# Norm centring folded into weights, C of the last tokens spread by a load, and a new order of the expert stage

### What is the reference?

```python
xn = layernorm(x)                                   # (4, 1024, 128)
# inside the layer: rms norm, in-projection to u and z, causal convolution of u, dt, b, c
da, db = exp(dt[..., None] * a), (dt * u)[..., None] * b[:, :, None, :]
h = da_t * h + db_t                                 # along the tokens, for each of 16 states
y_t = einsum('bds,bs->bd', h, c_t)
y = ((y + u * d) * silu(z)) @ out_proj_w + out_proj_b
x = x + layernorm(xn + y)

xt = layernorm(x)
combine = top-2 softmax weights of xt @ Wg          # (tokens, 8)
h = relu(einsum('nd,edf->enf', xt, W1))             # 128 -> 256
y = einsum('ne,end->nd', combine, einsum('enf,efd->end', h, W2))
out = x + layernorm(y)
```

### What was edited?

C of the last 128 tokens is written to a table in device memory and read back spread over all partitions, into two buffers that are no longer in use, instead of by sixteen one-hot matmuls. The two PSUM banks of those matmuls join the expert outputs, which now have four banks. x is centred once at the start; the output weights and their bias are centred over the output columns, so r comes out of the projection with mean zero and needs no centring, and so does the sum with centred x. The mean of x is added back in `complete`. Statistics of the sum are taken after it is handed to the transposes. `WHEN` gets new places, the expert inputs before the outputs of the preceding expert, and GpSimd's pieces all come after its last product. The idle matmuls that keep TensorE's clock are 8 and 6 instead of 8 and 16.

```diff
     SKIP_AT = 12
-    KEEP = (8, 16)
+    KEEP = (8, 6)
 
     b_rows = nc.dram_tensor("b_rows", (2, states, T), F32, kind="Internal").ap()
+    c_rows = nc.dram_tensor("c_rows", (states, SUB[1]), F32, kind="Internal").ap()
...
         bcT = [sb(f"bcT{c}", T) for c in range(2)]
         dtr = sb("dtr", T)
         dtu = [sb(f"dtu{c}", W) for c in range(2)]
+        c_last = [dtu[BEFORE], u2[OWN]]
...
         g = [gates[:, H * AT[j]:H * AT[j] + SW[j]] for j in range(SUBS)]
-        r, x1, xn1T, acc = (two(n, 1) for n in ("r", "x1", "xn1T", "acc"))
-        xc, fin = r, acc
+        r, xc, xn1T, acc = (two(n, 1) for n in ("r", "xc", "xn1T", "acc"))
+        full, fin = r, acc
...
@@ -182,8 +184,8 @@
 
         G = ps("G", 3 * T)
         GB, GA = G[:, 0:T], G[:, T:3 * T]
-        EO = [GB, GA[:, 0:T]]
         CB = [GA[:, T:2 * T], ps("CB", T)[:, :]]
+        EO = [GB, GA[:, 0:T], CB[0], CB[1]]
...
+
+        def c_of(n):
+
+            if n < states:
+                return CB[n % 2][:, 0:SUB[0]]
+            q, at = divmod((n - states) * SUB[1], W)
+            return c_last[q][:, at:at + SUB[1]]
+
+        def y_takes(j):
+
+            return sum(-(-w // T) for w in SW[0:j])
+
+        def tiles_to(j):
+
+            return sum(ST[0:j])
...
 
         WHEN = {
-            "take_y": (0, 16.05), "transpose_y": (1, 16.2), "times_z": (2, 16.2), "project_out": (3, 16.4),
-            "add_x0": (4, 16.4), "rstd_r": (4.5, 16.4), "add_x": (6, 16.6), "rstd_y": (6.5, 16.6),
-            "silu_z": (1, LAST + 1), "keep_clock": (5, 6),
-            "transpose_x1": (7, 16.8), "take_xn1T": (7, 16.8), "gate": (9, 17), "rank": (10, 17), "exp_logits": (10, 17.25),
-            "weigh": (11, 17.2),
-            "expert_in": list(zip((8, 10, 12, 15, 16.3, 16.6, 16.9, 17.2), (17.4 + 0.2 * e for e in range(n_exp)))),
-            "relu": list(zip((8, 10, 12, 15, 16.3, 16.6, 16.9, 17.2), (17.4 + 0.2 * e for e in range(n_exp)))),
-            "expert_out": list(zip((11, 13.5, 16.1, 16.5, 16.7, 17.1, 17.3, 17.5), (17.7 + 0.2 * e for e in range(n_exp)))),
-            "mix": list(zip((12.5, 16.1, 16.3, 16.5, 16.7, 17.1, 17.3, 17.5), (17.7 + 0.2 * e for e in range(n_exp)))),
-            "stats_o": (17.95, 20), "rstd_o": (18, 20), "finish": (18, 20)}
+            "take_y": (0, 16.05), "transpose_y": (1, 16.2), "times_z": (1.5, 16.2), "project_out": (2, 16.4),
+            "add_x0": (3, 16.4), "rstd_r": (3.5, 16.4), "add_x": (4, 16.6), "look_y": (8, 16.65), "rstd_y": (8.5, 16.65),
+            "silu_z": (1, LAST + 1), "keep_clock": (3, 4), "complete": (17.15, 17.9),
+            "transpose_x1": (5, 16.58), "take_xn1T": (5, 16.58), "gate": (6.5, 16.7), "rank": (10, 17), "exp_logits": (12, 16.72),
+            "weigh": (13, 17.15),
+            "expert_in": list(zip((6, 7.5, 10.5, 13.5, 15.5, 16.25, 16.55, 16.75), (17.4 + 0.2 * e for e in range(n_exp)))),
+            "relu": list(zip((6, 7.5, 10.5, 13.5, 15.5, 16.25, 16.55, 16.75), (17.4 + 0.2 * e for e in range(n_exp)))),
+            "expert_out": list(zip((9, 12, 15, 16.05, 16.5, 16.6, 17.05, 17.2), (17.7 + 0.2 * e for e in range(n_exp)))),
+            "mix": list(zip((14.5, 16.1, 16.3, 16.5, 16.7, 17.1, 17.25, 17.3), (17.7 + 0.2 * e for e in range(n_exp)))),
+            "stats_o": (17.35, 20), "rstd_o": (17.4, 20), "finish": (17.5, 20)}
         ROUTE = 8
...
                     sp.dma_start(w1_sb[:, :], w1).then_inc(experts_loaded, 16)
                     sp.dma_start(w2_sb[:, :], w2).then_inc(experts_loaded, 16)
+            sp.dma_start(c_rows, bcT[OWN][C_AT:C_AT + states, AT[1]:T]).then_inc(c_stored, 16)
+            sp.wait_ge(c_stored, 16)
+            sp.wait_ge(ud_ready, H)
+            for q in range(H):
+                sp.dma_start(c_last[q][:, :], c_rows[q * states // H:(q + 1) * states // H, :].rearrange("(a s) t -> a (s t)", a=1)
+                             .to_broadcast([P, W])).then_inc(c_spread, 16)
             for j in range(SUBS):
                 sp.wait_ge(out_ready, j + 1)
                 sp.dma_start(out_v[j], tiles(fin[j][:, :])).then_inc(out_stored, 16)
...
                     pool.wait_ge(o_normed, j + 1)
-                    gp.tensor_tensor(fin[j][:, :], acc[j][:, :], x1[j][:, :], ALU.add).then_inc(out_ready, 1)
+                    pool.wait_ge(full_ready, j + 1)
+                    gp.tensor_tensor(fin[j][:, :], acc[j][:, :], full[j][:, :], ALU.add).then_inc(out_ready, 1)
...
             pool.wait_ge(rest_loaded, 16)
             pool.wait_ge(conv_done, 1)
-            gp.tensor_scalar(rest("wout"), rest("wout"), 0.25, 1.0, ALU.mult, ALU.mult)
             gp.tensor_scalar(half_bz[:, :], rest("bias_z"), 0.5, 1.0, ALU.mult, ALU.mult)
...
 
             pool.wait_ge(x0_ready, 1)
+            pool.wait_ge(out_centered, 1)
             gp.tensor_tensor(tiles(x0b[:, :]), tiles(x0b[:, :]),
...
@@ -479,8 +506,7 @@
                 gp.tensor_tensor(halves(flat_db(n))[:, :, 1:], of_sub(dtu[OWN], j),
                                  part(b_bc[:, s * T:(s + 1) * T], j).unsqueeze(1).to_broadcast([P, H, SUB[j]]),
                                  ALU.mult).then_inc(db_done, 1)
-                run(pieces, n - states - LEAD, n - states - LEAD + 1)
-            run(pieces, states - LEAD, LAST + 1)
+            run(pieces, 0, LAST + 1)
...
@@ -610,8 +636,7 @@
                 act.wait_ge(ysum_done, states * (j + 1) + j + 1)
                 for a in range(0, SW[j], T):
                     b = min(a + T, SW[j])
-                    last = ac.activation(ysb[j][:, a:b], Y[:, y_at[j] + a:y_at[j] + b], ACT.Copy)
-                last.then_inc(y_taken, 1)
+                    ac.activation(ysb[j][:, a:b], Y[:, y_at[j] + a:y_at[j] + b], ACT.Copy).then_inc(y_taken, 1)
...
 
             def transpose_y(j):
-                pe.wait_ge(y_taken, j + 1)
                 pe.wait_ge(z_taken, H)
                 if j:
                     pe.wait_ge(route, ROUTE * (j - 1) + 1)
-                for h in range(H):
-                    for t in range(ST[j]):
+                pe.wait_ge(out_centered, 1)
+                for t in range(ST[j]):
+                    pe.wait_ge(y_taken, y_takes(j) + t * inner // T + 1)
+                    for h in range(H):
                         yT = transpose(tile(yT_of(j, h), t), ysb[j][:, t * inner + h * P:t * inner + (h + 1) * P])
-                    yT.then_inc(yT_done, 1)
+                yT.then_inc(yT_done, 1)
...
             def transpose_x1(j):
-                pe.wait_ge(xc_ready, j + 1)
                 for t in range(ST[j]):
+                    pe.wait_ge(xc_ready, tiles_to(j) + t + 1)
                     xT = transpose(tile(CHAIN, t), tile(xc[j], t))
                 xT.then_inc(xn1T_done, 1)
...
                     n = n_exp * j + e
                     pe.wait_ge(relu_done, FH * (n + 1))
-                    if n >= 2:
-                        pe.wait_ge(mixed, n - 1)
+                    if n >= len(EO):
+                        pe.wait_ge(mixed, n - len(EO) + 1)
                     for t in range(ST[j]):
                         for k in range(FH):
-                            last = mm(tile(EO[n % 2], t), tile(hT[n % 2][:, k * SUB[j]:(k + 1) * SUB[j]], t),
+                            last = mm(tile(EO[n % len(EO)], t), tile(hT[n % 2][:, k * SUB[j]:(k + 1) * SUB[j]], t),
                                       w2_sb[:, (e * FH + k) * P:(e * FH + k + 1) * P], start=k == 0, stop=k == FH - 1)
...
                 j, s = divmod(n, states)
-                spread_c(n)
+                if not j:
+                    spread_c(n)
                 if j:
                     run(pieces, s, s + 1)
                 if n:
...
             def normalize(kind, i, n, dst, src, at=0, tile_done=None):
+                if i == OWN:
+                    dve.wait_ge(x_centered, 1)
                 for t in range(n):
-                    last = ve.tensor_scalar(dst(t), src(t), mv[kind][i][:, 2 * t:2 * t + 1],
-                                            rs[kind][i][:, at + t:at + t + 1], ALU.subtract, ALU.mult)
+                    scale = rs[kind][i][:, at + t:at + t + 1]
+                    if i == OWN:
+                        last = ve.tensor_scalar(dst(t), src(t), scale, 1.0, ALU.mult, ALU.mult)
+                    else:
+                        last = ve.tensor_scalar(dst(t), src(t), mv[kind][i][:, 2 * t:2 * t + 1], scale,
+                                                ALU.subtract, ALU.mult)
                     if tile_done is not None:
                         last.then_inc(tile_done, 1)
                 return last
...
             stats_x(OWN)
+            dve.wait_ge(stats_done["x"], 2)
+            for t in range(TT):
+                last = ve.tensor_scalar(tile(xt[OWN], t), tile(xt[OWN], t), mv["x"][OWN][:, 2 * t:2 * t + 1], 1.0,
+                                        ALU.subtract, ALU.mult)
+            last.then_inc(x_centered, 1)
             dve.wait_ge(zeroed, 1)
             convolve()
             normalize_x(OWN)
```

(74 more changed lines are left out.)

### What does the profiler show before the change?

How to read it: one execution, slowest core, us unless ns; L and a number is a source line. 1 busy time by engine, 2 the same in 40 slices (tenths; PEclk the granted TensorE clock), 3 DMA queues, 4 the chain that set the end, 5 groups by cost and what they waited for, 6 DMA issues and landing times.

```text
span 165.3 us, 2633 instructions; the slowest of 8 cores (163.8 to 165.3 us)
## 1 busy us (share of the span) xinstructions
PE 115.3 (70%) x502; PEld 71.1 (43%) x504; DVE 133.6 (81%) x297; ACT 94.1 (57%) x223; POOL 91.7 (55%) x92
## 2 busy tenths in 40 slices
PE   5899899926920040148668677768699989999970
PEld 1343333202200010035546446648347667878960
DVE  3669429979879899999999999996999894755642
ACT  3048485488999977864666645586008713433320
POOL 4329401399999998999866895000549000220092
PEclk9999999995555555555555555795999999999997
DMA  3810049998749854100000000000000000000002
GB/s 75 218 51 0 2 114 350 272 280 274 257 110 377 147 131 194 61 0 0 0 0 2 0 0 4 2 0 0 2 0 2 4 0 2 0 4 0 0 2 63
DMA packets 3707, 12.39 MB, mean 75 GB/s; under 512 B 326, under 2 KB 1862, under 8 KB 2668
## 3 DMA queue, kind: packets, MB, share of 16 engines
q1 hardware_dynamic: 3692, 12.23, 25.2%
HBM read 11.91 MB, written 0.33 MB: 74 GB/s over the span
## 4 chain that ended last, share of the span: by engine, by line
PE 37%; DVE 24%; issue 18%; ACT 13%; POOL 3%; DMA 2%; DVEq 1%; ACTq 1%; POOLq 0%
PE Y L685 11%; PE G L848 8%; PE HT L836 7%; DVE hc L1052 6%; DVE hs L1042 4%; ACT Y L600 3%; PE HT L731 2%; DVE db L1025 2%; PE Y L806 2%; DMA xt<-x_before 2%; PE G L769 2%; POOL db L460 1%; DVE early L973 1%; PE G L760 1%; ACT G L600 1%
## 5 line engine op out<-in xcount | busy, mean ns | idle before, releaser
L685 PE MATMUL Y<-fw,hc 128*128 128x128 f32 x128 | 28.5, 371 | 14.9 <-DVE hc L1052 14.8
L685 PEld LDWEIGHTS Y<-fw,hc 128*128 128x128 f32 x128 | 21.2, 194 | 25.3 <-issue 24.5
L479 POOL TENSOR_TENSOR db<-dtu,b_bc 128x768 f32<-128x768 f32 x16 | 29.1, 1839 | 4.4 <-DVE hs L1042 4.0
L460 POOL TENSOR_TENSOR db<-dtu,b_bc 128x1024 f32<-128x1024 f32 x8 | 19.6, 2450 | 2.9 <-ACT dtu L592 2.8
L848 PE MATMUL G<-w_sb,hT 128*128 128x128 f32 x128 | 17.4, 279 | 0.3 <-ACT hT L635 0.3
L393 POOL TENSOR_SCALAR rs_r<-mv_r 128x3 f32<-128x3 f32 (+1 forms) x2 | 0.6, 282 | 29.9 <-DVE mv_r L880 29.9
L836 PE MATMUL HT<-xn1T,w_sb 128*128 128x384 f32 (+1 forms) x64 | 16.9, 386 | 0.0
L848 PEld LDWEIGHTS G<-w_sb,hT 128*128 128x128 f32 x128 | 15.7, 192 | 1.0 <-issue 0.4
L457 POOL TENSOR_TENSOR db<-dtu,b_bc 128x512 f32<-128x512 f32 x8 | 10.4, 1305 | 8.2 <-DVE dtu L982 8.2
L639 ACT ACTIVATE hT<-HT 128x384 f32<-128x384 f32 x16 | 7.7, 488 | 11.9 <-PE HT L836 11.9
L1042 DVE TENSOR_TENSOR_SCAN hs<-HT,db 128x770 f32<-128x770 f32 x8 | 14.0, 1756 | 0.0
(11 more groups left out here) (180 smaller groups left out, 259.0 us busy)
## 6 DMA issues: line engine op xcount, KB each, us to landing
b_bc<-b_rows SPq DMA_DIRECT2D x6, 1024.0 KB, 8.1
b_bc<-b_rows SPq DMA_DIRECT2D x4, 512.0 KB, 4.6
w_sb<-w SPq DMA_DIRECT2D x2, 1024.0 KB, 19.6
rw<-rest_w SPq DMA_DIRECT2D x1, 513.5 KB, 6.2
fw<-first_w SPq DMA_DIRECT2D x1, 327.0 KB, 3.2
xt<-x_before SPq DMA_DIRECT2D x1, 256.0 KB, 2.8
xt<-x_own SPq DMA_DIRECT2D x1, 256.0 KB, 5.2
out_x<-acc SPq DMA_DIRECT2D x1, 192.0 KB, 2.1
```

Of the source, the lines that this page charges most:

```text
L460: last = gp.tensor_tensor(halves(big(db, s)), halves(dtu[BEFORE][:, :]), b_bc[:, s * T:(s + 1) * T].unsqueeze(1).to_broadcast([P, H, T]), ...
L479: gp.tensor_tensor(halves(flat_db(n))[:, :, 1:], of_sub(dtu[OWN], j), part(b_bc[:, s * T:(s + 1) * T], j).unsqueeze(1).to_broadcast([P, H, ...
L685: return mm(dst, src, first("ident"), start=start, stop=stop, is_transpose=True)
```

### How long did it take before?

| what | before |
|---|---|
| median of 3 runs | 168.21 us (167.91 to 170.6) |
| the profiled execution's own time | 167.65 us |
| its span, slowest core (cores 163.8 to 165.3) | 165.3 us |
| busy: TensorE, VectorE, ScalarE, GpSimd | 115.3, 133.6, 94.1, 91.7 us |
| the chain that ended last: TensorE, VectorE, issue, ScalarE | 37%, 24%, 18%, 13% |

### Faster or slower?

Run time went down by 2.5%.

The changed kernel takes 163.40 us (median of 10 runs, 162.66 to 164.37) against 167.76 us before (10 runs in the same measurement). The ratio is 0.9747, with a 95% interval of 0.9720 to 0.9774: 2.5% faster, which is 4.2 us by the ratio. Runs in which a whole die ran slow are left out of every ratio here, but not of the medians. Where a difference is said to be by the ratios, it is the difference of two ratios times 167.7 us.

A forecast was written before the change was run, and what follows sets the result against it. The prediction took TensorE to bound the kernel from 124.5 us on, its start set by VectorE's chain. 168.2 us less 4.5 for the earlier start, plus 0.5 for waits, gave 164.2 us, between 161.5 and 167.5.

The forecast's parts named there:

- a shorter chain ahead of the experts: VectorE's chain of residual and norms sets when the first expert may start; shortening it starts that 4.0 to 4.5 us earlier.
- TensorE bounds the expert stage, so the end moves with its start: From 124.5 us on TensorE is the bound, its expert matmuls waiting 0.3 us and nothing; the first expert's start sets the end.
- 2.0 us out of VectorE's chain: Ahead of the first expert: centring of r and second centring dropped, second look moved behind the transposes, 0.68 us each.
- 2.2 us from two fewer short steps: Order table puts two fewer short-scan steps ahead of the first expert, each a 0.69 us scan and 0.39 us product.
- 0.5 us given back: In the expert stage VectorE has more scan steps beside experts; waits on it cost 0.5 us.
- The sum itself: Whole kernel: 168.2 us less 4.5 for the earlier start of the first expert, plus 0.5 for waits, gives 164.2 us.
- its own range for the start: The first expert was expected to start 4.0 to 4.5 us earlier.
- naming the spreads: In the expert stage sixteen spreads of C leave TensorE; no size was given.
- The new early work is free: Ahead of the chain: centring x, near 1 us, fits a 1.40 us gap; centring weights, about 2 us, one of 3.91.
- The clock: At the experts' start: ten fewer idle matmuls halve TensorE's clock, ten microseconds' work takes five more, giving 169 us.

### Why was the prediction right, and where its steps missed?

The forecast was 164.2 us, 161.5 to 167.5; measured were 163.4 us. The direction, the size and the range held. The mechanism that it named, a shorter chain ahead of the experts, was there and gave the largest single part. That the total came out within a microsecond is in part luck: one step was far too large, and two gains that the sum didn't have made up for it.

**The main cause.** VectorE's chain ahead of the first expert became shorter, because the centring went into weights and into x. With the order table of the kernel before and all the rest of the change, the kernel took 165.67 us with the two centrings and the look (the statistics of the sum) put back into the chain, and 164.04 without them: 1.85 us of the 4.2 by the ratios. The two also differ by ten idle matmuls of TensorE ahead of the experts, which account for at most 0.4 us of it by the trace. The second part is GpSimd's order: the kernel before with GpSimd's sixteen products run first, and nothing else changed, took 166.66 us against 167.73, 1.2 us by the ratio. The third part is about 1.0 us outside the spans, a span being the time from a core's first instruction to its last. The new order table gave the last 0.4 us, which the intervals can't tell from nothing.

**TensorE bounds the expert stage, so the end moves with its start: right in the main.** On a core with full clock TensorE was busy for 34.7 of the 36 us from 123 to 159 before the change. The start moved by 3.7 us and the end by 3.4. But the stage isn't a fixed length that a start only shifts: it took 35.9 us before, 35.1 with GpSimd's products first, 34.6 with all of the change but the new order table, and 36.3 in the end.

**2.0 us out of VectorE's chain: about right.** With the order table of before, taking the centrings and the look out moved the start by 1.7 us (122.9 to 121.2), the idle matmuls' part included. In the new order it moved by 1.8 us. The sum left out the aggregation of 0.31 us that leaves the chain too. And the first centring had stood in the wait for GpSimd, which raises the variance to the power that scales r; now VectorE is idle for 0.46 us there.

**2.2 us from two fewer short steps (a scan and a product with C each) ahead of the experts, and 0.5 us given back: this step missed.** The new table does start the experts 1.8 us earlier, at 119.4 instead of 121.2 us. But it gives 1.6 us of that back in the stage, three times what the prediction allowed. The two steps are not removed, they are moved: their transposes come to stand between experts, which adds 0.7 us of work to TensorE there, and its idle time grows from 1.1 to 2.0 us, 0.5 of it by waits for VectorE's products. With the old table alone put back the kernel took 164.04 against 163.40 us, so the table was worth 0.4 us by the ratios, not 1.7. The whole change did lengthen the stage by only 0.4 us, close to the 0.5 given back, but because GpSimd's order had shortened it by 0.7 us elsewhere.

**The sum itself.** Its terms, 2.0 and 2.2 us, make 4.2, and it took 4.5, at the far end of its own range for the start. The start moved by 3.7. It also began from 168.2 us, a median of three runs, where ten runs gave 167.76.

**What the sum left out.** It had no term for GpSimd. In the kernel before, GpSimd did its last seven products beside VectorE's short steps, some ahead of the first expert and some behind it, and the scans that met one took 0.84 to 1.14 us instead of 0.69. Of the 1.2 us that this cost, 0.7 was in the expert stage. It had no term for the time outside the spans either, the kernel's time less its slowest span. That was 2.2 to 2.8 us for the kernel before and for that kernel with GpSimd's products first, and 1.5 to 1.6 us for the changed kernel and the seven variants of it, so it belongs to neither the order table, the chain nor the load of C, each of which some variant lacks. Behind the last instruction the first two kernels show two packets on the instruction queues, on every core, and the other eight kernels none. That points at where the program's text happens to end, but no run changed this alone, so its cause stays open. Nor had it a term for the banks and the spreads of C, beyond naming the spreads: in the new order, with C by matmul and two banks, the kernel took 165.11 us, 1.6 us more by the ratios; 0.9 us of stage is the banks' and 0.6 the spreads'. Without them the new order would have lost to the old order with them (164.04 us). In the old order the stage shrank by only 0.2 us when they came in.

So the step above was too large by 1.3 us net, and the two missing gains, 1.2 us of GpSimd's order and 1.0 outside the spans, more than made up for it.

**The new early work is free: right.** Behind the gap of 3.91 us, which fell to 2.32, the next operation starts at 22.69 instead of 22.60 us.

**The clock: did not strike, but was near.** The changed kernel ran its experts at 1.00 with ten fewer idle matmuls. It could do so because its chain is short: with the centring back in the chain and the new order, TensorE idled 2.37 us, its clock fell to half at the experts' start, and the kernel took 169.41 us. The prediction had named this as its strongest way to a loss, with 169 us. Ten more idle matmuls brought it to 165.84, so the clock alone cost 3.6 us, not 5.

One small loss stays unexplained. Behind the last matmul the changed kernel needs 5.3 us to its end against 4.8 before (core 4); 0.35 us of it lie between the last look, 0.75 instead of 0.40 us ahead of its aggregation, with no wait in the profile that accounts for it. The kernels with the centring in the chain need 4.8 to 4.9 us, those without it 5.2 to 5.3.

### What carries over to other kernels?

Before counting a moved piece of work as gain, price the place where it lands: here 1.8 us of earlier start were worth 0.4 us of time, because the moved steps brought work and waits into the bound stage. Work that leaves a chain, such as a centring folded into weights, paid nearly in full here, while work that changes its neighbours pays in places the diff does not show: look which engine runs beside the chain, and whether the operations in it lengthen while it does. Whoever lengthens or shortens a wait of TensorE should set the number of idle matmuls anew, as 2 us too few cost 3.6 us here, and too many can hold back the work behind them. And compare the kernel's time with its slowest span before explaining a gain: about 1.0 us of this one was in no timeline.

### What did the runs show of the hardware?

GpSimd's products lengthen VectorE operations with two inputs in SBUF, and not those with one input in PSUM. Beside a running GpSimd product the scan took 0.84 to 1.24 us instead of 0.69, and the three sums of r and x 2.19 instead of 0.88. The product with C took 0.39 us beside it as long as C came from PSUM (the kernel before, where five products of GpSimd ran from 123.7 to 128.4 us and three products with C between them took 0.39 each), but 0.88 instead of 0.40 once C was read from SBUF. So with the load of C there is more for GpSimd's products to disturb; that the two changes belong together for this reason is argued, as no run has the load of C in the old order of GpSimd at full clock. The Trainium skill's page "SBUF — State Buffer", section "Who interferes with whom", says that a VectorE instruction with two SBUF inputs contends with a GpSimd instruction that reads SBUF. By that rule the PSUM product should be spared, and the trace agrees with 0.39 us. The same page calls the loser fully blocked until the other ends. Here a scan grew by 0.15 to 0.55 us beside GpSimd products of 0.8 to 0.9 us each; that is less than one product, and would fit a wait for the rest of one under way, which no run here tests.

The granted clock fell to half on some cores and not on others of one execution. Near 112 us one core of eight dipped before the change and two after, behind short idle times between 108 and 112 us. In the four microseconds from 104 us on, the dipping cores of the changed kernel show 0.83 and 0.90 and its others 0.53 to 0.80, so they were granted the full clock earlier and lost it again. (Before the change the core that dipped shows 0.86 there, but one that did not shows 0.88.) As the slowest core sets the time, a dip on one core costs the whole kernel 1.0 to 1.3 us, by the spans of the slowest and the median core. Why the moments differ from core to core stayed open.

The end of a kernel can hold time that no instruction shows. In the two kernels with two instruction packets behind the last instruction the time outside the slowest span was 2.2 to 2.8 us, in the eight without them 1.5 to 1.6 us. The larger packet came 1.8 to 2.3 us behind the last instruction of its core.
